# Leaving the LSTM history scaled and multiplying decoding's first weights by the inverse instead, on GpSimd

### Which function is being tuned?

```python
def _lstm_dir(x, Wi, Wh, b):
    def step(carry, xt):
        h, c = carry
        zg = xt @ Wi + h @ Wh + b
        i, f, g, o = jnp.split(zg, 4, axis=-1)
        c = jax.nn.sigmoid(f) * c + jax.nn.sigmoid(i) * jnp.tanh(g)
        h = jax.nn.sigmoid(o) * jnp.tanh(c)
        return ((h, c), h)
...
hf = _lstm_dir(h, wif, whf, bf)
hb = _lstm_dir(h[:, ::-1], wibk, whbk, bbk)[:, ::-1]
mem = jnp.concatenate([hf, hb], axis=-1)
gate_s = jax.nn.sigmoid(jax.nn.relu(mem @ sw1 + sb1) @ sw2 + sb2)
gate_t = jnp.tanh(jax.nn.relu(mem @ tw1 + tb1) @ tw2 + tb2)
g = gate_s * gate_t
return _ln(jax.nn.relu(g @ dw1 + db1) @ dw2 + db2, dg, dbeta)
```

### What does the change do?

The LSTM stage no longer multiplies the history by the inverse; the history stays scaled, and the stage ends when its last h is written. Decoding gets `w_inv`, and GpSimd, idle there before, multiplies the first gate matrices in place: for each expert, once its six loads have landed, two operations on `s1` and two on `t1`, each 128 partitions by 512 elements (the two blocks of one direction). TensorE waits for the first two before the expert's `s1` matmuls and for all four before its `t1` matmuls, in the first chunk only.

```diff
--- before.py
+++ after.py
@@ -954,7 +954,7 @@
             dve.wait_ge(lo_done, N)
 
 
-def stage_decode(nc, hist, spare, n_in, h_in, w_s1, w_s2, w_t1, w_t2, w_d1, w_d2, w_r, cols, h_out):
+def stage_decode(nc, hist, w_inv, spare, n_in, h_in, w_s1, w_s2, w_t1, w_t2, w_d1, w_d2, w_r, cols, h_out):
 
 
 
@@ -999,6 +999,7 @@
         w_loaded = [sem(f"w_loaded{e}") for e in range(E)]
         cols_loaded, const_done = sem("cols_loaded"), sem("const_done")
         rep_done = sem("rep_done")
+        w_unscaled = sem("w_unscaled")
         n_loaded, h_loaded = sem("n_loaded"), sem("h_loaded")
         log_mm, log_out = sem("log_mm"), sem("log_out")
         soft = sem("soft")
@@ -1083,6 +1084,9 @@
                     job = i * E + e
                     if 0 in ns and first_trip:
                         pe.wait_ge(w_loaded[e], 16 * 6)
+                        pe.wait_ge(w_unscaled, 4 * e + 2)
+                    if 2 in ns and first_trip:
+                        pe.wait_ge(w_unscaled, 4 * e + 4)
                     for n in ns:
                         w, m = (s1, t1)[n // 2], n % 2
                         if e:
@@ -1144,6 +1148,16 @@
                 trip(i, i == 0)
             mean(trips, -1)
             variance(trips, -1)
+
+        @block.gpsimd
+        def _(pool):
+            for e in range(E):
+                pool.wait_ge(w_loaded[e], 16 * 6)
+                for w in (s1, t1):
+                    for d in range(2):
+                        rows = w[:, e, 2 * d:2 * d + 2]
+                        nc.gpsimd.tensor_scalar(rows, rows, w_inv[:, d * E + e:d * E + e + 1], 1.0, ALU.mult, ALU.mult
+                                                ).then_inc(w_unscaled, 1)
 
         @block.scalar
         def _(act):
@@ -1952,7 +1966,7 @@
                 copy_sums(2 * Q_TILES - 1)
 
 
-def stage_lstm(nc, w_mv, half_scale, w_inv, xw, hist):
+def stage_lstm(nc, w_mv, half_scale, xw, hist):
     SLOT = 16
     PARTS_IN = 2
     WIN = 3 * SLOT
@@ -1960,7 +1974,6 @@
     GROUPS, PAIR = 4, 2
     STARTS = [0] + list(range(8, T, LOAD))
     CHUNK_OF = [(lo, min(hi, T)) for lo, hi in zip(STARTS, STARTS[1:] + [T])]
-    KEEP = 107
     with ExitStack() as ctx:
         sems = []
         ctx.callback(end_stage, nc, sems)
@@ -1986,7 +1999,6 @@
             [sem(f"{n}{g}") for g in range(GROUPS)]
             for n in ("xw_put", "z_ready", "turned", "z_done", "tanh_done", "prod_done", "c_done", "h_factors", "hi_done",
                       "now_done", "lo_done"))
-        kept = sem("kept")
         block = ctx.enter_context(nc.Block())
 
         def members(g):
@@ -2084,12 +2096,6 @@
                 pool.wait_ge(now_done[g], j + 1)
                 nc.gpsimd.tensor_tensor(columns(g, 0), now(g, j), columns(g, 1), ALU.subtract).then_inc(lo_done[g], 1)
 
-            def keep(i, d, row):
-                first = i * KEEP if d == 0 else T - (i + 1) * KEEP
-                there = hist[:, d, row, first:first + KEEP]
-                e = row % E
-                nc.gpsimd.tensor_scalar(there, there, w_inv[:, d * E + e:d * E + e + 1], None, ALU.mult).then_inc(kept, 1)
-
             for j in range(2):
                 for g in range(GROUPS):
                     put(g, j)
@@ -2103,20 +2109,8 @@
                 if n >= 1 and j1 + 2 < T:
                     pool.wait_ge(z_done[g1], j1 + 1)
                     put(g1, j1 + 2)
-                if n >= 2 and j2 >= KEEP and g2 == 3:
-                    i, row = divmod(j2 - 2, KEEP)
-                    if i >= 1 and row < 4 * E:
-                        if row == 0:
-                            for g in range(GROUPS):
-                                pool.wait_ge(z_done[g], KEEP * i + 1)
-                                pool.wait_ge(now_done[g], KEEP * i)
-                        keep(i - 1, *divmod(row, 2 * E))
             for g in range(GROUPS):
-                pool.wait_ge(z_done[g], T)
                 pool.wait_ge(now_done[g], T)
-            for row in range(4 * E):
-                keep(T // KEEP - 1, *divmod(row, 2 * E))
-            pool.wait_ge(kept, 4 * E * (T // KEEP))
 
         @block.scalar
         def _(act):
@@ -2231,9 +2225,9 @@
         half_scale, w_inv = keep("half_scale", [P, 2, 2 * E]), keep("w_inv", [P, 2 * E])
         stage_lstm_inputs(nc, *by_expert(oe), a["attn_out_w"], (a["wi_f"], a["wi_b"]), a["cols_xw"], xw, a["wh"], w_mv, half_scale, w_inv)
         hist = keep("hist", [P, 2, 2 * E, T])
-        stage_lstm(nc, w_mv, half_scale, w_inv, xw, hist)
+        stage_lstm(nc, w_mv, half_scale, xw, hist)
         spare = w_mv[:].rearrange("p d e k j w x -> p (d e k j w x)").bitcast(F32)
-        stage_decode(nc, hist, spare, n1, h1, a["sig_w1"], a["sig_w2"], a["tan_w1"], a["tan_w2"], a["dec_w1"], a["dec_w2"],
+        stage_decode(nc, hist, w_inv, spare, n1, h1, a["sig_w1"], a["sig_w2"], a["tan_w1"], a["tan_w2"], a["dec_w1"], a["dec_w2"],
                      a["router_w"], a["cols_dec"], h2)
 
     stage_norm(nc, "norm2", h2, n2)
```

### Where does the old version spend its time?

How to read it: one execution, slowest core, us unless ns; L and a number is a source line. 1 busy time by engine, 2 the same in 40 slices (tenths; PEclk the granted TensorE clock), 3 DMA queues, 4 the chain that set the end, 5 groups by cost and what they waited for, 6 DMA issues and landing times. The chain is left out here.

```text
span 4324.4 us, 249947 instructions; the slowest of 8 cores (4298.9 to 4324.4 us)
## 1 busy us (share of the span) xinstructions
PE 3852.9 (89%) x103768; PEld 3155.2 (73%) x103768; DVE 3470.8 (80%) x19186; ACT 1661.5 (38%) x7046; POOL 1741.6 (40%) x9142
## 2 busy tenths in 40 slices
PE   3557699996989999999999999999999999989635
PEld 1134234336989999999999999999999999975313
DVE  3334588754569999999999999999999999984337
ACT  1332266564833333333333333333333333323215
POOL 0000000000046666666666666666666666650003
PEclk6777699897999999999999999999999999999866
DMA  2127434317510000000000000000000000001020
GB/s 56 35 72 181 76 61 71 57 28 235 184 53 8 15 8 8 8 15 8 8 15 8 8 8 15 8 8 11 13 8 8 15 8 8 7 20 59 28 61 12
DMA packets 146192, 164.41 MB, mean 38 GB/s; under 512 B 22026, under 2 KB 131730, under 8 KB 144786
## 3 DMA queue, kind: packets, MB, share of 16 engines
q1 hardware_dynamic: 144658, 152.37, 14.3%
q0 software_dynamic: 1152, 8.39, 0.6%
HBM read 103.05 MB, written 57.43 MB: 37 GB/s over the span
## 5 line engine op out<-in xcount | busy, mean ns | idle before, releaser
L2053 PE MATMUL lstm_z_ps<-lstm_w_mv,lstm_h_st 128*32 128x256 f16 x47936 | 1831.7, 273 | 6.7 <-POOL lstm_h_st L2085 6.3
L2044 PE MATMUL lstm_z_ps<-lstm_w_mv,lstm_h_st 128*32 128x256 f16 x47936 | 1830.1, 273 | 6.0 <-DVE lstm_gates L2136 6.0
L2141 DVE STREAM_TRANSPOSE lstm_zt<-lstm_z_ps 128x256 f32<-128x256 f32 x2996 | 1347.8, 450 | 53.0 <-PE lstm_z_ps L2053 28.4
L2053 PEld LDWEIGHTS lstm_z_ps<-lstm_w_mv,lstm_h_st 128*32 128x32 f16 x47936 | 1265.8, 97 | 75.4 <-POOL lstm_h_st L2085 48.1
L2127 ACT ACTIVATE lstm_gates<-lstm_z 128x16 f32<-128x16 f32 x2996 | 647.6, 216 | 1726.1 <-DVE lstm_z L2148 1726.1
L2044 PEld LDWEIGHTS lstm_z_ps<-lstm_w_mv,lstm_h_st 128*32 128x32 f16 x47936 | 1224.2, 96 | 92.7 <-DVE lstm_gates L2136 6.3
L2085 POOL TENSOR_TENSOR lstm_h_st<-lstm_hist,lstm_h_st 128x4 f16<-128x4 f32 x2992 | 656.8, 220 | 605.3 <-DVE lstm_prod L2155 577.1
L2080 POOL TENSOR_TENSOR lstm_hist<-lstm_o_scaled,lstm_tc 128x4 f32<-128x4 f32 x2996 | 608.3, 203 | 377.0 <-issue 6.6
L2148 DVE TENSOR_REDUCE lstm_z<-lstm_zt 128x16 f32<-128x48 f32 x2996 | 648.0, 216 | 0.2
L2074 POOL COPY lstm_zt<-lstm_xw 128x16 f32<-128x16 f32 x2996 | 594.3, 199 | 109.2 <-DMA lstm_xw<-scratch_xw 108.9
L2131 ACT ACTIVATE lstm_tc<-lstm_gates 128x4 f32<-128x4 f32 x2996 | 565.8, 189 | 0.3 <-DVE lstm_gates L2159 0.3
(11 more groups left out here) (227 smaller groups left out, 2480.9 us busy)
## 6 DMA issues: line engine op xcount, KB each, us to landing
lstm_xw<-scratch_xw SPq DMA_DIRECT2D x60, 384.0 KB, 3.8
scratch_xw<-xw_x SPq DMA_DIRECT2D x24, 748.0 KB, 3.5
atte_q<-scratch_atte_q SPq DMA_DIRECT2D x96, 93.6 KB
atte_k<-scratch_atte_k SPq DMA_DIRECT2D x96, 93.6 KB
xw_raw<-in_wh POOLq DMA_DIRECT2D x8, 1024.0 KB, 9.9
scratch_xw<-xw_x SPq DMA_DIRECT2D x8, 752.0 KB, 6.3
scratch_atte_v<-attep_v SPq DMA_DIRECT2D x20, 256.0 KB, 7.6
atte_v<-scratch_atte_v SPq DMA_DIRECT2D x16, 320.0 KB
```

The lines of the kernel that those rows point to most:

```text
L2044: mm = nc.tensor.matmul(z_ps[g][32 * tile:32 * tile + 32, 0:GATE_COLS * 32], hi_alone(g, s, k), w_mv[:, d, own.start + s, k, tile, 1], sta ...
L2053: mm = nc.tensor.matmul(z_ps[g][32 * tile:32 * tile + 32, 0:GATE_COLS * 32], lo_then_hi(g, s, k), w_mv[:, d, own.start + s, k, tile, 0], s ...
L2141: nc.vector.transpose(zt[:, g, j % 2, :, 0:PARTS_IN * SLOT], z_ps[g][:, 0:GATE_COLS * 32]).then_inc(turned[g], 1)
```

### What were the times without the change?

| what | value |
|---|---|
| time, median of 3 (lowest to highest) | 4464.63 us (4347.28 to 4505.47) |
| profiled execution: time / span | 4326.16 us / 4324.4 us |
| TensorE matmuls busy (share) | 3852.9 us (89%) |
| VectorE busy | 3470.8 us (80%) |
| ScalarE busy | 1661.5 us (38%) |
| GpSimd busy | 1741.6 us (40%) |
| DMA moved | 164.41 MB |

### Did it help?

The edit saved 0.58% of the run time.

Over 42 executions each, the ratio of the time after to the time before is 0.9942 (95% interval 0.9918 to 0.9965): 0.6% faster, 15 to 36 us of some 4350. The medians are 4490.58 us before and 4331.0 us after; both samples spread over 200 us, and the ratio leaves disturbed executions out, so it is the ratio that measures the change and not the difference of the medians.

A forecast was written before the change was run, and what follows sets the result against it. The LSTM loop was taken to be bound by TensorE, waiting for GpSimd's low half of h. The terms -16 - 9 + 4 = -21 us, from the median of 4464.63 us, gave 4444 us, range 4315 to 4490 us.

The forecast's parts named there:

- Step 1: LSTM loop: bound by TensorE, which waits because GpSimd, busy rescaling, is late with the low half of h.
- Step 2: LSTM loop: a set of sixteen rescaling operations costs about 2.3 to 3 us; six sets, 14 to 18 us, all on the path.
- Step 3: After the last LSTM step: the seventh set runs alone for 8.66 us, in which the next stage can't begin.
- Step 4: Decoding: sixteen added GpSimd multiplications, 1.3 to 2.1 us each; only expert 0's first two on the path, 2.6 to 4.2 us.
- Step 5: Start of decoding: TensorE's slow first sixteen matmuls, 8.24 us against 5.20 us, may move by 3 us either way.

### Why was the prediction right, and where a term was off?

The prediction was a small gain: 16 us less in the LSTM loop, 9 us less behind it, 4 us more in decoding, in sum -21 us or 0.5%. The measured ratio is 0.9942 (0.9918 to 0.9965), and the stretches that the change touches sum to -21.8 us. It also held the change to be well within 2%. The steps of that sum were borne out, the price in decoding only in its direction; the time that was stated in microseconds was not (see the range below).

**Main cause.** GpSimd was on TensorE's path inside the recurrence although it was busy only 40% of the span. Once after each of 96 steps it did 0.564 us of rescaling ahead of the next write of h and its low half; the low half came late, and TensorE lost about 0.165 us. With these operations alone left out the loop took 2635.2 us; with them 2651.7 us; after the change, which moves the factor into weights, 2635.9 us. That is the gain of 16 us. Behind the loop sixteen more ran with nothing beside them; there the change gained 9.1 us (16.6 to 7.5 us up to decoding's first matmul).

**Step 1, that GpSimd comes late with the low half of h and TensorE waits.** Right, and that it is a delay in GpSimd's queue and not the amount of its work is shown: the same rescaling in halves of 425 ns over twice the steps took 2641.05 us although GpSimd worked 28 us longer on it, and in pairs in half the steps 2670.4 us. With the same operations in another form, 369 ns each, it took 2635.55 us, as without them. Where two follow each other (2 x 0.564 = 1.13 us) a step cost 0.73 us; one of 0.564 us cost 0.165 to 0.17 us, one of 0.425 us 0.03 us, one of 0.369 us nothing. All four lie close to one line, the duration less 0.40 us. The 0.40 us was worked out from the case of 0.564 us alone, and the other three were expected from it; that it is idle time of GpSimd ahead of its next urgent operation is an inference, not a row.

**Step 2, its size.** The prediction counted transposes: 66 in a 60 us stretch with rescaling against 68.6 at the pace of the stretch without, so 2.3 to 3 us a set and 14 to 18 us in six. It was 16.5 us by the kernel with the loop's operations left out (2651.7 to 2635.2 us). Counting events per stretch found what the idle columns of the page don't show directly: TensorE's matmuls waited just 6.3 us for the low half of h over the whole span before, and the weight loads 48.1 us, of which 23.7 us stay with no rescaling in the loop.

**Step 3, the sixteen operations behind the last step.** Right: they took 8.66 us in the timeline of before, and 9.1 us were gained from the last write of h to decoding's first matmul (median of the cores, 16.6 to 7.5 us).

**Step 4, decoding.** The placement was right: only expert 0's first two multiplications meet a waiting TensorE, the rest hides behind matmuls. With all sixteen left out, what follows the first gate matmul became shorter by only 0.5 us. The price of one multiplication was mis-sized: 1.3 to 2.1 us, by lines through an operation in the one-scalar form (107 elements), a copy (16) and a product of two tensors (749). It measured 0.69 us where VectorE did not interfere. The first two together took 1.37 to 2.65 us over the eight cores (median 2.25 us, 2.02 us on the slowest), because on most cores GpSimd and VectorE held each other up, which the prediction did not have; TensorE's wait grew by 2.45 us against the kernel after without the multiplications and by 2.6 us against before, in place of 4. So part of an element price that was too high was made up by a delay that was not foreseen.

Form decides the price: with one scalar 107 elements took 564 ns, with two scalars 369 ns, and 512 elements 692 ns:

```profile
L1159 POOL TENSOR_SCALAR dec_s<-dec_s,lstm_w_inv x8: 691/692/1335, 3895.9 to 3915.6; 128x512 f32<-128x512 f32 x8
```

From the last two, an element costs (692 - 369) / 405 = 0.8 ns; the one-scalar form, by its two lengths, (564 - 425) / 53 = 2.6 ns; the slopes used in the prediction were 1.9 and 3.8 ns. The Trainium skill, in "GPSIMD Engine Reference", section "Elementwise — side-by-side cycle accounting", puts the best loop at about 1.8 cycles an element, 769 ns for 512 elements. The trace of after has 692 ns for a whole such operation, so the page's figure is too high for it, and the measurement decides.

**Step 5, the slow start.** The prediction allowed TensorE's slow start to move by 3 us either way. On the slowest cores it did not: the first sixteen gate matmuls took 8.05 us after the change and 8.24 us before, where the next sixteen took 5.20 us in both. Over the eight cores the time from the first gate matmul of `s1` to the first of `t1` was 5.2 to 8.1 us before (median 6.85) and 6.7 to 7.9 us after (median 7.35), so if it moved, then by less than the cores differ. The granted clock was 0.61 in the 15 us from 3880 before (for the most part its lower level, 1.2 GHz), 0.82 in the next and 1.00 (2.4 GHz) after that; after the change it was 0.55, 0.77 and 1.00 in the stretches at the same times. TensorE stood idle ahead of decoding for 18.4 us before and 12.2 us after on these two cores, and a median of 18.5 and 9.4 us over the eight; on these two cores the clock was low when decoding began.

**The range.** 4315 to 4490 us was set by the spread of single executions of before, some eight times the effect. The stated time, 4444 us, was 21 us under a median of only three such executions. Over 42 executions the medians were 4490.58 us before and 4331.0 us after: the stated time is 113 us above the measured one, and 4331.0 us lies within the range by its width, not by the sum. What bears the sum out is the ratio and the lengths of the stages.

### What carries over to other kernels?

An engine at 40% can still be on the path of a recurrence: ask of each side job in its queue whether it is longer than the idle time until its next urgent operation. If it is, cut it in pieces, spread it over more steps, or make it shorter; both worked here (halves recovered 10.7 us, a faster form of the same operation 16 us). Here the form alone gave 19.4 us of the 21.8 us, without moving the work. If it is a constant factor, fold it into weights that are loaded later, where it is less work and most of it hides behind the rest. For prices, compare only operations of the same form, and read a stage's change from the stage when whole times scatter by more than it.

### What did the runs show of the hardware?

GpSimd's multiplication by a scalar for each partition took 564 ns for 128x107 float32 written with one scalar and 369 ns written with a second scalar of 1.0 and a second multiply, the same result. Why the form with more arithmetic is faster no run here shows.

GpSimd and VectorE held each other up in decoding. In the timeline of after both run at once:

```profile
3895.93 2.02 POOL L1159 TENSOR_SCALAR dec_s<-dec_s,lstm_w_inv 128x512 f32<-128x512 f32 x2 [17.50 <-DMA dec_d<-in_dec_w]
3896.10 2.71 DVE L1280 TENSOR_TENSOR dec_log<-dec_log,dec_top 128x375 f32<-128x375 f32 x4
...
3903.12 1.36 POOL L1159 TENSOR_SCALAR dec_s<-dec_s,lstm_w_inv 128x512 f32<-128x512 f32 x2 [3.17 <-DMA dec_d<-in_dec_w]
...
3904.45 2.02 POOL L1159 TENSOR_SCALAR dec_t<-dec_t,lstm_w_inv 128x512 f32<-128x512 f32 x2
3904.57 2.31 DVE L1293 TENSOR_TENSOR dec_log<-dec_log,dec_top 128x375 f32<-128x375 f32 x3
```

and VectorE's same two groups before:

```profile
3892.94 1.93 DVE L1266 TENSOR_TENSOR dec_log<-dec_log,dec_top 128x375 f32<-128x375 f32 x4
...
3900.64 1.47 DVE L1279 TENSOR_TENSOR dec_log<-dec_log,dec_top 128x375 f32<-128x375 f32 x3
```

On core 1 of the same execution (the timelines above are of the slowest core) the two did not meet, and both were short:

```profile
3870.25 1.93 DVE L1280 TENSOR_TENSOR dec_log<-dec_log,dec_top 128x375 f32<-128x375 f32 x4
...
3872.44 1.37 POOL L1159 TENSOR_SCALAR dec_s<-dec_s,lstm_w_inv 128x512 f32<-128x512 f32 x2 [16.39 <-DMA dec_d<-in_dec_w]
```

Two multiplications take 1.36 us beside VectorE's reciprocal of one input (3902.03 to 3904.53) but 2.02 us beside its operations on two tiles of SBUF; and those took 2.71 us for four (1.93 us before) and 2.31 us for three (1.47 us before). With the multiplications left out of the kernel after, the four took 1.92 or 1.93 us on every core. The Trainium skill, in "SBUF — State Buffer", section "SBUF: two separate sides", says that VectorE with two SBUF inputs and GpSimd take a shared pair of ports by an exclusive lock for a whole instruction, and that the other one blocks. By that rule, the trace agrees: VectorE's groups were longer by 0.78 and 0.84 us, where one multiplication of GpSimd takes 0.69 us, and GpSimd's pairs by 0.66 us, where one operation of VectorE takes 0.48 us.

On the path it cost what the first two multiplications took over 1.36 us: nothing on one core, 1.29 us on another, about 0.9 us at the median. What VectorE lost was off the path as far as the stages show it: behind the first gate matmul the multiplications cost 0.5 us in all.
